# Folding of the value and output weights moved behind the next sequence's masks, with a new order of steps on all engines

**Trace summary.** One profiled execution on the slowest core, in us unless ns is written; L12 is line 12 of the kernel. 1 busy time (PEld: TensorE's weight loads), 2 busy tenths in 40 slices (PEclk: granted clock), 3 DMA queues, 4 the chain that ended last, 5 costly groups with the idle time before them and its releaser, 6 DMA issues.

```text
span 2143.6 us, 47126 instructions
## 1 busy us (share of the span) xinstructions
PE 1885.3 (88%) x20040; PEld 812.5 (38%) x20040; DVE 1545.3 (72%) x2524; ACT 919.2 (43%) x1460; POOL 1100.1 (51%) x822
## 2 busy tenths in 40 slices
PE   5999965789999989999999899999999999999974
PEld 2333332334334434443344344433443344334421
DVE  5545547877887778778877887788678877887733
ACT  2334421334554455445544554445444544454431
POOL 2122223655774476547655765467457654665520
PEclk9789977799999999999999999999999999999986
DMA  2200001211311122112112221131112211221100
GB/s 57 80 11 11 1 1 59 85 53 63 119 60 58 63 89 78 59 64 99 64 49 97 80 80 51 60 119 60 60 61 89 85 65 50 79 70 51 51 1 20
DMA packets 91750, 131.42 MB, mean 61 GB/s; under 512 B 16242, under 2 KB 35856, under 8 KB 91536
## 3 DMA queue, kind: packets, MB, share of 16 engines
q1 hardware_dynamic: 91540, 128.41, 17.3%
HBM read 24.54 MB, written 1.05 MB: 12 GB/s over the span
## 4 chain that ended last, share of the span: by engine, by line
PE 45%; DVE 26%; POOL 18%; issue 6%; ACT 2%; DMA 2%; SPq 1%; POOLq 0%; DVEq 0%; ACTq 0%
PE ps_z L1081 12%; DVE t L755 5%; POOL prob L493 5%; POOL prob L499 5%; PE ps_r L1003 5%; POOL prob L503 4%; POOL k_hat L489 4%; DVE pt L793 3%; PE ps_z L1074 3%; DVE n_tmp L719 2%; DVE n_tmp L717 2%; DVE t L675 2%; PE ps_s L1058 2%; DVE top L784 2%; PE ps_z L887 2%
## 5 line engine op out<-in xcount | busy, mean ns | idle before, releaser
L755 DVE TENSOR_TENSOR t<-ps_r,rot 128x1024 f32<-128x1024 f32 x384 | 453.7, 1207 | 61.6 <-PE ps_r L1003 55.3
L1003 PE MATMUL ps_r<-xs,w_qk_sb 128*128 128x512 f32 x768 | 426.6, 649 | 72.0 <-ACT sq L555 71.1
L493 POOL TENSOR_TENSOR prob<-prob,top 128x1024 f32<-128x1024 f32 x96 | 184.0, 1916 | 444.1 <-DVE top L784 444.1
L1081 PE MATMUL ps_z<-z,vo 128*128 128x512 f32 x768 | 355.5, 606 | 2.2 <-ACT z L577 2.2
L555 ACT ACTIVATE sq<-ps_r 128x512 f32<-128x512 f32 x384 | 229.5, 598 | 273.8 <-DVE t L755 273.7
L489 POOL TENSOR_TENSOR q_hat<-t 128x512 f32<-128x512 f32 x192 | 242.6, 1272 | 196.9 <-DMA t<-t 194.8
L489 POOL TENSOR_TENSOR k_hat<-t 128x512 f32<-128x512 f32 x192 | 242.3, 1278 | 35.3 <-DMA t<-t 35.3
L1074 PE MATMUL ps_z<-pt,xtk 32*128 32x512 f32 x1536 | 198.9, 632 | 63.4 <-DVE pt L793 40.1
L577 ACT ACTIVATE z<-ps_z 128x512 f32<-128x512 f32 x384 | 207.4, 598 | 77.4 <-PE ps_z L1074 76.7
L1003 PEld LDWEIGHTS ps_r<-xs,w_qk_sb 128*128 128x128 f32 x768 | 120.1, 192 | 300.3 <-ACT sq L555 199.7
L1081 PEld LDWEIGHTS ps_z<-z,vo 128*128 128x128 f32 x768 | 141.0, 191 | 183.9 <-issue 160.9
(11 more groups left out here) (188 smaller groups left out, 2585.2 us busy)
## 6 DMA issues: line engine op xcount, KB each, us to landing
t<-t SPq DMA_DIRECT2D x768, 128.0 KB, 2.1
rot<-in_dram SPq DMA_DIRECT2D x12, 512.0 KB, 4.5
w_qk_sb<-in_dram SPq DMA_DIRECT2D x24, 256.0 KB, 3.2
w_vt_sb<-in_dram SPq DMA_DIRECT2D x6, 512.0 KB, 5.2
w_o_sb<-in_dram SPq DMA_DIRECT2D x6, 512.0 KB, 6.6
z<-q_hat SPq DMA_DIRECT2D x128, 16.0 KB
w_sb<-in_dram SPq DMA_DIRECT2D x6, 341.0 KB
x_tok<-in_dram SPq DMA_DIRECT2D x4, 256.0 KB, 3.8
```

The source lines that it names most:

```text
L493: nc.gpsimd.tensor_tensor(s, s, top[:, (TT * u + n) % P_SLOTS, :].unsqueeze(2).to_broadcast([P, HEADS, 2 * WIN]), ALU.subtract).then_inc(l ...
L755: nc.vector.tensor_tensor(t12[:, slot, :, :], ps_r[n % 2][:, :].unsqueeze(1).to_broadcast([P, 2, SEQ]), rot[:, n // PAIRS, :, :], ALU.mult ...
L1003: nc.tensor.matmul(ps_r[n % 2][:, :], w_qk_sb[:, n, :], xs[:, seq, WIN:WIN + SEQ], start=True, stop=True).then_inc(projected.sem, 1)
L1081: ins = nc.tensor.matmul(ps_z[:, 0, :], vo[:, h, :], z[:, h, :], start=(h == 0), stop=False, skip_group_check=True)
```

**Starting point.**

- median of three runs: 2136.09 us (2131.37 to 2141.48)
- the profiled execution: 2145.36 us, span 2143.6 us
- TensorE matmul busy (PE): 1885.3 us, 88%
- TensorE weight load (PEld), beside it: 812.5 us, 38%
- VectorE busy (DVE): 1545.3 us, 72%
- ScalarE busy (ACT): 919.2 us, 43%
- GpSimd busy (POOL): 1100.1 us, 51%
- chain that ended last: PE 45%, DVE 26%, POOL 18%, issue 6%
- `rotate`, DVE line 755, x384: mean 1207 ns
- `keyed`, DVE line 776, x96: mean 1217 ns
- `out`, PE line 1081, x768: mean 606 ns, 355.5 us busy
- `square`, ACT line 555, x384: mean 598 ns

**Task.**

```python
def attn_layer(x, Wqkv, qs, ksc, Wo):
    q, k, v = jnp.split(x @ Wqkv, 3, -1)          # 16 heads of 64
    q = l2norm(q) * qs
    k = l2norm(k) * ksc
    q = q * cos * scale + rotate_half(q) * sin * scale
    k = k * cos * inv + rotate_half(k) * sin * inv
    out = local_attention(q, k, v)                # 32 queries see 64 keys, softmax
    return out @ Wo

for i in range(DEPTH):                            # 6
    x = attn_layer(shift_tokens(x), ...) + x
    x = ffn_layer(shift_tokens(x), ...) + x       # layer norm, x @ W1, gelu gate, @ W2
```

**Patch.** The folding (`vo`) moves in TensorE's list from before the first scores to between projections 5 and 6, behind the masks of the next layer's first sequence, and its wait is for those masks. The scores no longer wait for its copies; the first `sums` of each unit and the first `out` do. The load of the next layer's weights is issued one sequence later. The four lists are drawn up anew; in TensorE's, the four `out` groups stand apart from each other, the mixes come two or three projections later, and projections 12 to 15 stand partly behind `nback` and the first `spread`.

```diff
--- before.py
+++ after.py
@@ -71,40 +71,41 @@
 
 
 TENSOR_STEPS = [
-    ("mix", 3, 2), ("project", 12, 1), ("project", 13, 1), ("sums", 2, 1), ("out", 0, 2), ("project", 14, 1),
-    ("nback", 0, 1), ("project", 15, 1), ("spread", 0, 1), ("xturn", 0, 1), ("mean", 0, 3), ("out", 1, 2),
-    ("spread", 1, 1), ("var", 0, 3), ("sums", 3, 1), ("spread", 2, 1), ("out", 2, 2), ("rows", 0, 3),
-    ("spread", 3, 1), ("out", 3, 2), ("nturn", 1, 1), ("vo", 0, 2), ("hid", 0, 3), ("score", 0, 1), ("hid", 1, 3),
-    ("score", 1, 1), ("hid", 2, 3), ("score", 2, 1), ("project", 0, 0), ("xturn", 1, 1), ("down", 0, 3),
-    ("score", 3, 1), ("project", 1, 0), ("mix", 0, 1), ("project", 2, 0), ("project", 3, 0), ("project", 4, 0),
-    ("project", 5, 0), ("mix", 1, 1), ("project", 6, 0), ("project", 7, 0), ("sums", 0, 0), ("project", 8, 0),
-    ("mix", 2, 1), ("project", 9, 0), ("sums", 1, 0), ("project", 10, 0), ("nturn", 0, 0), ("project", 11, 0),
+    ("spread", 1, 1), ("sums", 2, 1), ("xturn", 0, 1), ("mean", 0, 3), ("xturn", 1, 1), ("spread", 2, 1),
+    ("sums", 3, 1), ("var", 0, 3), ("spread", 3, 1), ("out", 0, 2), ("rows", 0, 3), ("nturn", 1, 1), ("score", 0, 1),
+    ("hid", 0, 3), ("out", 1, 2), ("score", 1, 1), ("hid", 1, 3), ("score", 2, 1), ("hid", 2, 3), ("score", 3, 1),
+    ("down", 0, 3), ("project", 0, 0), ("out", 2, 2), ("project", 1, 0), ("project", 2, 0), ("out", 3, 2),
+    ("project", 3, 0), ("project", 4, 0), ("mix", 0, 1), ("project", 5, 0), ("vo", 0, 2), ("project", 6, 0),
+    ("sums", 0, 0), ("project", 7, 0), ("mix", 1, 1), ("project", 8, 0), ("project", 9, 0), ("sums", 1, 0),
+    ("project", 10, 0), ("nturn", 0, 0), ("project", 11, 0), ("mix", 2, 1), ("project", 12, 0), ("project", 13, 0),
+    ("mix", 3, 1), ("nback", 0, 0), ("spread", 0, 0), ("project", 14, 0), ("project", 15, 0),
 ]
 VECTOR_STEPS = [
-    ("flip", 3, 2), ("rotate", 10, 1), ("rotate", 11, 1), ("newton", 0, 1), ("rotate", 12, 1), ("rotate", 13, 1),
-    ("rotate", 14, 1), ("rotate", 15, 1), ("keyed", 0, 1), ("keyed", 1, 1), ("rstd", 0, 3), ("keyed", 2, 1),
-    ("keyed", 3, 1), ("gain", 0, 3), ("newton", 1, 1), ("gated", 0, 3), ("mask", 0, 1), ("max", 0, 1),
-    ("gated", 1, 3), ("mask", 1, 1), ("max", 1, 1), ("gated", 2, 3), ("mask", 2, 1), ("psum", 0, 1), ("max", 2, 1),
-    ("rotate", 0, 0), ("flip", 0, 1), ("mask", 3, 1), ("rotate", 1, 0), ("max", 3, 1), ("psum", 1, 1),
-    ("rotate", 2, 0), ("rotate", 3, 0), ("flip", 1, 1), ("rotate", 4, 0), ("rotate", 5, 0), ("psum", 2, 1),
-    ("rotate", 6, 0), ("rotate", 7, 0), ("flip", 2, 1), ("psum", 3, 1), ("rotate", 8, 0), ("rotate", 9, 0),
+    ("keyed", 0, 2), ("rotate", 14, 2), ("rotate", 15, 2), ("keyed", 1, 2), ("keyed", 2, 2), ("rstd", 0, 4),
+    ("keyed", 3, 2), ("gain", 0, 4), ("newton", 1, 2), ("mask", 0, 2), ("gated", 0, 4), ("max", 0, 2), ("mask", 1, 2),
+    ("max", 1, 2), ("gated", 1, 4), ("mask", 2, 2), ("gated", 2, 4), ("max", 2, 2), ("psum", 0, 2), ("rotate", 0, 1),
+    ("psum", 1, 2), ("flip", 0, 2), ("rotate", 1, 1), ("mask", 3, 2), ("rotate", 2, 1), ("max", 3, 2), ("psum", 2, 2),
+    ("rotate", 3, 1), ("rotate", 4, 1), ("flip", 1, 2), ("rotate", 5, 1), ("flip", 2, 2), ("rotate", 6, 1),
+    ("rotate", 7, 1), ("psum", 3, 2), ("rotate", 8, 1), ("rotate", 9, 1), ("flip", 3, 2), ("rotate", 10, 1),
+    ("rotate", 11, 1), ("newton", 0, 1), ("rotate", 12, 1), ("rotate", 13, 1),
 ]
 SCALAR_STEPS = [
-    ("xsq", 0, 3), ("xcopy", 0, 1), ("nevac", 1, 1), ("bias", 0, 3), ("vocopy", 0, 2), ("gelu", 0, 3), ("gelu", 1, 3),
-    ("gelu", 2, 3), ("exp", 0, 1), ("new", 0, 3), ("x1", 0, 2), ("xcopy", 1, 1), ("square", 0, 0), ("exp", 1, 1),
-    ("exp", 2, 1), ("zcopy", 0, 1), ("square", 1, 0), ("zcopy", 1, 1), ("square", 2, 0), ("square", 3, 0),
-    ("zcopy", 2, 1), ("zcopy", 3, 1), ("square", 4, 0), ("square", 5, 0), ("exp", 3, 1), ("zcopy", 4, 1),
-    ("zcopy", 5, 1), ("square", 6, 0), ("zcopy", 6, 1), ("zcopy", 7, 1), ("square", 7, 0), ("zcopy", 8, 1),
-    ("zcopy", 9, 1), ("square", 8, 0), ("nevac", 0, 0), ("square", 9, 0), ("zcopy", 10, 1), ("zcopy", 11, 1),
-    ("square", 10, 0), ("square", 11, 0), ("zcopy", 12, 1), ("zcopy", 13, 1), ("zcopy", 14, 1), ("zcopy", 15, 1),
-    ("square", 12, 0), ("square", 13, 0), ("nrows", 0, 0), ("square", 14, 0), ("square", 15, 0), ("center", 0, 2),
+    ("square", 12, 2), ("square", 13, 2), ("zcopy", 12, 3), ("zcopy", 13, 3), ("zcopy", 14, 3), ("square", 14, 2),
+    ("zcopy", 15, 3), ("square", 15, 2), ("center", 0, 4), ("xsq", 0, 4), ("xcopy", 1, 2), ("xcopy", 0, 2),
+    ("nevac", 1, 2), ("bias", 0, 4), ("gelu", 0, 4), ("gelu", 1, 4), ("gelu", 2, 4), ("exp", 0, 2), ("exp", 1, 2),
+    ("square", 0, 1), ("new", 0, 4), ("exp", 2, 2), ("square", 1, 1), ("square", 2, 1), ("x1", 0, 3),
+    ("square", 3, 1), ("square", 4, 1), ("zcopy", 0, 2), ("zcopy", 1, 2), ("vocopy", 0, 3), ("square", 5, 1),
+    ("zcopy", 2, 2), ("zcopy", 3, 2), ("exp", 3, 2), ("square", 6, 1), ("square", 7, 1), ("zcopy", 4, 2),
+    ("zcopy", 5, 2), ("zcopy", 6, 2), ("square", 8, 1), ("nevac", 0, 1), ("square", 9, 1), ("zcopy", 7, 2),
+    ("square", 10, 1), ("zcopy", 8, 2), ("zcopy", 9, 2), ("square", 11, 1), ("zcopy", 10, 2), ("zcopy", 11, 2),
+    ("nrows", 0, 1),
 ]
 GPSIMD_STEPS = [
-    ("lower", 1, 2), ("scale", 1, 2), ("pnorm", 0, 2), ("lower", 2, 2), ("scale", 2, 2), ("add", 0, 1),
-    ("lower", 3, 2), ("pnorm", 1, 2), ("add", 1, 1), ("scale", 3, 2), ("add", 2, 1), ("add", 3, 1), ("pnorm", 2, 2),
-    ("add", 4, 1), ("add", 5, 1), ("pnorm", 3, 2), ("add", 6, 1), ("add", 7, 1), ("add", 8, 1), ("add", 9, 1),
-    ("add", 10, 1), ("add", 11, 1), ("add", 12, 1), ("add", 13, 1), ("add", 14, 1), ("add", 15, 1), ("lower", 0, 1),
-    ("scale", 0, 1),
+    ("add", 6, 2), ("add", 7, 2), ("add", 8, 2), ("add", 9, 2), ("add", 10, 2), ("add", 11, 2), ("add", 12, 2),
+    ("add", 13, 2), ("add", 14, 2), ("add", 15, 2), ("lower", 0, 2), ("scale", 0, 2), ("lower", 1, 2),
+    ("scale", 1, 2), ("pnorm", 0, 2), ("lower", 2, 2), ("scale", 2, 2), ("add", 0, 1), ("pnorm", 1, 2), ("add", 1, 1),
+    ("lower", 3, 2), ("add", 2, 1), ("pnorm", 2, 2), ("scale", 3, 2), ("add", 3, 1), ("add", 4, 1), ("add", 5, 1),
+    ("pnorm", 3, 2),
 ]
 
 
@@ -430,7 +431,7 @@
                         load_qk(layer + 1, c // 4)
                     if c % PAIRS == PAIRS - 1:
                         load_rot(c // PAIRS)
-                if seq == 1 and c == 0 and layer + 1 < DEPTH:
+                if seq == 2 and c == 0 and layer + 1 < DEPTH:
                     sp.wait_ge(vo_made.sem, vo_made.done(layer, 3))
                     load_vo(layer + 1)
                 if seq == 2 and c == 2 and layer:
@@ -969,8 +970,7 @@
 
             def make_vo(layer):
                 pe.wait_ge(vo_in.sem, vo_in.done(layer, 31))
-                pe.wait_ge(keyed.sem, keyed.at(layer * BATCH, 3) if layer else 0)
-                pe.wait_ge(masked.sem, masked.at(layer * BATCH - 1, TT - 1))
+                pe.wait_ge(masked.sem, masked.at(layer * BATCH, TT - 1) if layer else 0)
                 for r in range(2):
                     for e in range(2):
                         if r:
@@ -1004,8 +1004,7 @@
                 elif kind == "sums":
                     if n == 0:
                         pe.wait_ge(masked.sem, masked.at(u - 1, TT - 1))
-                        if layer:
-                            pe.wait_ge(vo_copied.sem, vo_copied.done(layer - 1, 3))
+                        pe.wait_ge(vo_copied.sem, vo_copied.done(layer_seq(max(u - 1, 0))[0], 3))
                     elif n == 2:
                         pe.wait_ge(z_copied.sem, z_copied.at(u - 1, 4 * (TT - 1) + 1))
                     bank = ps_s[:, 0, :] if n < 2 else ps_z[:, 1, :]
@@ -1047,7 +1046,6 @@
                     ins.then_inc(x_turned.sem, 1)
                 elif kind == "score":
                     pe.wait_ge(masked.sem, masked.at(u, n - 1) if n else masked.at(u - 1, TT - 1))
-                    pe.wait_ge(vo_copied.sem, vo_copied.done(layer, 3))
                     pe.wait_ge(added.sem, added.all(u, range(2 * PAIRS)))
                     pe.wait_ge(keyed.sem, keyed.at(u, 3))
                     for c in range(PAIRS):
@@ -1077,6 +1075,7 @@
                 elif kind == "out":
                     if n == 0:
                         pe.wait_ge(z_copied.sem, z_copied.all(u, range(4 * TT - 4, 4 * TT)))
+                        pe.wait_ge(vo_copied.sem, vo_copied.done(layer, 3))
                     for h in range(4 * n, 4 * n + 4):
                         ins = nc.tensor.matmul(ps_z[:, 0, :], vo[:, h, :], z[:, h, :], start=(h == 0), stop=False, skip_group_check=True)
                     if n == 3:
```

**Forecast.** The prediction took TensorE to set the pace; 4.6 us a sequence filled less 3.5 given back, 22 x 1.1 = 24 us including the folding's share, gave 2136 - 24 = 2112 us, range 2060 to 2166.

**Outcome.** New time over old: 0.9881, so faster.

| | before | after |
|---|---|---|
| median | 2134.59 us (2131.37 to 2141.48, 4 runs) | 2112.13 us (2100.59 to 2115.71, 4 runs) |
| ratio | | 0.9881, 95% interval 0.9836 to 0.9927 |
| span of the profiled execution | 2143.6 us | 2110.2 us |

A forecast was written before the change was run, and what follows sets the result against it.

The forecast's parts named there:

- The folding: Ahead of the first scores: removing the wait is worth almost nothing; at most 18 us return if five foldings fill holes.
- the loss in the key stretch: Norms, spreads and key scalings, losing the output groups that covered VectorE's chain: 3.5 of the 4.6 us a sequence given back.
- the 8 that were guessed: Five foldings behind the first, moved into TensorE's holes: perhaps 8 us come back, counted within the 24 us gained.
- The holes to be filled: TensorE's waits for squares, transposed probabilities and turned input: 72 us in 15.8 sequences, 4.6 each, up to 101 us gained.
- The size of an output group: Three of four output groups, about 2.3 us each, move into the scores and early projections and can fill holes.
- the prediction's way to a slower kernel: Key stretch: TensorE waits for VectorE at each spread and first mask, 1.3 us a sequence net, 2165 us; slower 0.28.
- The sum over the units: All 22 sequences: 1.1 us each, 24 us gained in total, the folding's share included.

**Why the prediction was right.**

Forecast was 2112 us, 24 us faster, with a gain from filled holes larger than the loss in the key stretch (the norms, spreads and key scalings). Measured were 2112.13 us against 2134.59 us, ratio 0.9881. The direction and the mechanism, holes filled against holes opened, held. That the time was met to 0.1 us is luck: the same kernel measured again took 2120.7 us (ratio 0.9914), and terms of the sum were off in both directions.

In this part a unit's interval runs from one unit's `rows` step to the next one's, and the middle 20 intervals of each trace are compared.

**The main cause: TensorE's holes among projections and mixes were largely filled, by more than what opened elsewhere.** Its waits there for squares, transposed probabilities and the turned input fell from 72 to 23 us in 1120 us, and 37 us opened at the norms' return. In all, its idle time in the 20 intervals fell from 101.2 to 85.0 us. That output groups can fill these holes is shown by the old order with the folding, groups 1 to 3 and the first mix moved: the same holes fell from 72 to 34 us (the kernel was slower for another reason, below). With the new order kept and the four groups put back ahead of the scores, the kernel took 2337.4 us, a ratio of 1.093 to before, and the wait for squares was 42.1 us again. But the mixes' own two waits, 31.8 us before, stayed gone in that run, so their part of the gain may come from the mixes' later place and not from the groups; the two were not parted.

**The folding: nearly worthless, as said, and for the reason given.** The prediction read from the timeline that the folding's 3.55 us had no idle time behind it, so that there was no wait to take away. With the folding alone moved, in the old order, the kernel was 0.3% faster (ratio 0.9969, 0.9945 to 0.9993), 6 us against the 8 that were guessed; the 20 intervals of its trace show 1.5 us of them. The mechanism that was guessed for it, that the folding drops into holes, is mostly not what the traces show: with the later foldings left out of the changed kernel the time fell by 15.2 us (2120.7 to 2105.5), 3 us each, so in its new place the folding still costs nearly its full length. What the move does is to allow the order. There is one buffer of folded weights, and an output group of the old layer may not run behind the folding for the next one. With the folding ahead of the first scores no output group of that unit can stand among the scores. A second buffer, which would part the two, takes 8,192 bytes of every partition (16 x 128 float32) beside the 212,520 that the kernel's tensors take. Neither it nor the new order with the folding in its old place was tried, so that the order needs the move is read from the code and not measured.

**The holes to be filled, 4.6 us a unit: right in place, two thirds of them filled.** 72 us of waits fell to 23 in 15.8 units, 3.1 us a unit. The size of an output group was misread: the prediction said about 2.3 us, the timeline shows 3.60 us, since the trace lists each of the four float32 matmuls as two instructions, 0.45 us apart. This did no harm to the sum, which went by the holes and not by the filler.

**The loss in the key stretch, estimated at 3.5 us a unit: right in place, of another make.** The prediction named the empty place between the norms' return and the first spread. TensorE now waits there for VectorE's inverse root (27.0 us in 1120 us, 3.0 us at most) and for ScalarE's copy (10.3 us, 0.7 each time), 2.4 us a unit. Waits at each later spread and first mask, the prediction's way to a slower kernel, did not appear among TensorE's waits. The rest is a term that the prediction did not have: the clock. In the changed kernel the granted clock falls to 1.2 GHz right at this hole, 14 times and for 65 us in 1400 us, against 3 times and 14 us before. With three matmuls whose results nobody reads put into the hole there was no fall in the 20 intervals, and the kernel took 2090.3 us, 0.9772 of before. The 20 intervals took 1393.1 us instead of 1413.4, so the lowered clock cost 1.0 us a unit. Before, its falls cost at most about 0.5: the four units that they touched averaged 72.7 us against 70.0, 11 us in 20 units, and part of that is longer waits. The Trainium skill (TensorE: Matmul & The Clock Gate, "A second HAM failure mode: psum-queue depth-cycling") tells of such a case, a bf16 kernel in which short idle times of TensorE between groups of matmuls make the clock go back and forth and throughput is lost between the bursts. The traces here agree with that, for float32 matmuls: in one unit looked at closely the fall stands right behind waits of 1.2, 0.7 and 0.3 us, and the falls go when the hole is filled.

**The sum over the units.** 1.1 us a unit was forecast, over 22 units. The 20 intervals gave 12.5 us, 0.6 each; start and end of the six layers gave 7.7 us, where the forecast had 2.2 for its other two units. TensorE's idle time fell by 0.8 us a unit, which is what the 3.1 us filled and the 2.4 us opened leave, within 0.1. Its busy time rose by 0.2: the clock took more, and on the other side the same matmuls of a unit without a folding took 64.3 us at full clock instead of 65.0. Where these 0.7 us come from was not followed. At full clock the order alone is worth 70.0 - 68.8 = 1.2 us for a unit without a folding; close to the forecast's 1.1, and the clock's falls take about half of it back.

**What each part needs of the others.** Moving the folding, output groups 1 to 3 and the first mix in the old order made the kernel 4.6% slower (2237.2 us): holes among projections and mixes fell by half, but 63 us of new waits in 1120 us opened at the feed-forward's norm and the key scalings, and between 490 and 1890 us the clock stood at 1.2 GHz for 218 us, against 14 before. Which of the other moves repairs this (the later mixes, projections 14 and 15 behind the first spread, the turned inputs and sums between the spreads, or VectorE's and GpSimd's orders) was not parted, and stays open.

**What to carry to other kernels.**

When a step is moved so that something "waits no longer for it", look first whether anything waited: if the matmuls behind it start with no idle time, the move can hardly pay but through the orders that it permits. Count holes by what they do to the clock as well as by their length: here a hole of 2.4 us a unit at the norms' return cost another 1.0 us a unit through the lowered clock. And where TensorE must wait for a chain on other engines, a filler of matmuls in that hole, even ones that nobody reads, is a cheap test of how much of the time is the clock.

**What the hardware showed that was not expected.**

Adding 3.06 us of useless TensorE work to each of 24 units made the changed kernel faster, from ratios of 0.9881 and 0.9914 to before to a ratio of 0.9772. Its four runs lay within 6 us, where those of the changed kernel spread over 15 us and, the second time, 10 us.

The part of the program ahead of the layers, the same in all kernels, ended at 342.0 us in the profiled execution of the kernel before and at 328.8 us in that of the changed kernel, with granted clocks of 0.84 and 0.87 over the first 440 us; in six other profiles it ended between 330.2 and 343.6 us. So 13 us of difference between the two profiles come from no change of the code, as much as the 20 middle units gained.
